# Graph attention layer: one unit in eight turned by VectorE blocks and a DRAM scratch instead of by TensorE

### Which function is being tuned?

```python
# B, N, D, H = 8, 1024, 384, 12; head dimension 32; fp32 throughout
h = jnp.maximum(_layernorm(x), 0.0)
q = split_heads(h @ Wq + bq); k = split_heads(h @ Wk + bk); v = split_heads(h @ Wv + bv)
scores = jnp.einsum('bhqd,bhkd->bhqk', q, k) / sqrt(32) + beta * adj[:, None]
scores = jnp.where(adj[:, None] > 0, scores, -9e15)
probs = jax.nn.softmax(scores, axis=-1)
out = x + merge_heads(jnp.einsum('bhqk,bhkd->bhqd', probs, v))
```

### What does the change do?

Unit 1 of each eight is no longer turned by TensorE. VectorE transposes it in blocks of 32x32 into a new tile `blocks`, Sync stores `blocks` to a scratch tensor `turned` in DRAM with four DMAs and loads it back into the unit's `pT` slot with one. VectorE moves five halves of each eight units and ScalarE nine. The orders of all three engines are rewritten in periods of eight units, and TensorE's wait before a weighing also covers the fill. To make room, the masks are made in place: `adj` is loaded straight into the mask tile, and GpSimd works in halves of 512 columns through a temporary of half the size, which also holds the two `oT` tiles.

```diff
+SPILLED = 1
+DVE_HALVES = ((2, 1), (4, 0), (4, 1), (5, 0), (7, 1))
-        adj_t = sb("adj_t", [P, N])
+        blocks = sb("blocks", [P, N])
+        m_tmp = sb("m_tmp", [P, CW])
+        turned = nc.dram_tensor("turned", (P, NT, P), fp32, kind="Internal").ap()
 # Sync
+            def spill_blocks(n):
+                sp.wait_ge(blocks_done, n + 1)
+                if n > 0:
+                    sp.wait_ge(fill_ld, DMA * n)
+                for b in range(GH):
+                    sp.dma_start(turned.rearrange("(i c) k n -> i (c k) n", c=GH)[:, :, HD * b:HD * (b + 1)],
+                                 blocks[HD * b:HD * (b + 1), :].rearrange("i (a j) -> i a j", j=HD)).then_inc(spill_st, DMA)
+            def fill_turned(n):
+                slot, s = turned_to(GROUP_UNITS * n + SPILLED)
+                sp.wait_ge(spill_st, DMA * GH * (n + 1))
+                ...
+                sp.dma_start(pT[slot][:, :, s], turned).then_inc(fill_ld, DMA)
+            spill_and_fill(3)
             relay_sums(0)
+            spill_and_fill(4)
             store(sp, 0, out_st)
 ...
 # GpSimd, for each half of a mask tile
-                nc.gpsimd.tensor_scalar(m[:], adj_t[:], 0.0, MASKED, ALU.is_le, ALU.mult).then_inc(m_part, 1)
-                nc.gpsimd.tensor_scalar(adj_t[:], adj_t[:], nbeta[:, 0:1], None, ALU.mult).then_inc(m_part, 1)
-                nc.gpsimd.tensor_tensor(m[:], m[:], adj_t[:], ALU.add).then_inc(m_done, 1)
+                    nc.gpsimd.tensor_scalar(m_tmp[:], m[:, cols], 0.0, MASKED, ALU.is_le, ALU.mult).then_inc(m_part, 1)
+                    nc.gpsimd.tensor_scalar(m[:, cols], m[:, cols], nbeta[:, 0:1], None, ALU.mult).then_inc(m_part, 1)
+                    nc.gpsimd.tensor_tensor(m[:, cols], m[:, cols], m_tmp[:], ALU.add).then_inc(m_done if half else m_part, 1)
 # VectorE
+            def turn_probs(u):
+                n = u // GROUP_UNITS
+                dve.wait_ge(exp_done, u + 1)
+                if n > 0:
+                    dve.wait_ge(spill_st, DMA * GH * n)
+                nc.vector.transpose(blocks[:].rearrange("p (c k j) -> p c k j", c=GH, k=NT),
+                                    prob[u % P_SLOTS][:].rearrange("p (k i c) -> p c k i", i=HD, c=GH)).then_inc(blocks_done, 1)
+            for n in range(GROUPS):
+                u = GROUP_UNITS * n
+                turn_probs(u + SPILLED)
+                masked_max(u + 4)
+                masked_max(u + 5)
+                move_pt(u + 2, 1)
+                masked_max(u + 6)
+                masked_max(u + 7)
+                ...
+                move_pt(u + 4, 0)
+                masked_max_of(u + 8)
+                ...
+                move_pt(u + 4, 1)
+                move_pt(u + 5, 0)
+                masked_max_of(u + 9)
+                masked_max_of(u + 10)
+                move_pt(u + 7, 1)
+                masked_max_of(u + 11)
 # TensorE
+            for n in range(GROUPS):
+                u = GROUP_UNITS * n
+                scores(u + 3)
+                ...
+                scores(u + 4)
+                turn_probs(u, 1)
+                ...
+                    weigh_values(n - 1, 0)
+                scores(u + 5)
+                turn_probs(u + 2, 0)
+                turn_probs(u + 2, 1)
+                turn_probs(u + 3, 0)
+                scores(u + 6)
+                scores(u + 7)
+                turn_probs(u + 3, 1)
+                turn_probs(u + 4, 0)
+                turn_probs(u + 4, 1)
+                scores_of(u + 8)
+                ...
+                    weigh_values(n - 1, 1)
+                scores_of(u + 9)
+                turn_probs(u + 5, 0)
+                turn_probs(u + 5, 1)
+                turn_probs(u + 6, 0)
+                scores_of(u + 10)
+                turn_probs(u + 6, 1)
+                turn_probs(u + 7, 0)
+                ...
+                turn_probs(u + 7, 1)
+                if n < GROUPS - 1:
+                    turn_probs(u + 8, 0)
 # ScalarE
+            for n in range(GROUPS):
+                u = GROUP_UNITS * n
+                exponentials(u + 5)
+                move(u + 3, 1)
+                exponentials(u + 6)
+                exponentials(u + 7)
+                exponentials_of(u + 8)
+                ...
+                move(u + 5, 1)
+                move(u + 6, 0)
+                move(u + 6, 1)
+                move(u + 7, 0)
+                exponentials_of(u + 9)
+                move(u + 8, 0)
+                exponentials_of(u + 10)
+                move(u + 8, 1)
+                exponentials_of(u + 11)
+                move(u + 10, 0)
+                exponentials_of(u + 12)
+                move(u + 11, 0)
```

More of the change, by code:

```diff
@@ L98, in turned_to, with spilled, by_dve, last_move @@
     return (t // PAIR * H + h) % T_SLOTS, s
[L101 to L152, removed]
+def spilled(u):
+    return u % GROUP_UNITS == SPILLED
+def by_dve(u, half):
+    return (u % GROUP_UNITS, half) in DVE_HALVES
+TURNED = [(u, half) for u in range(UNITS) for half in range(2) if not spilled(u)]
+TURN = {turned: i for i, turned in enumerate(TURNED)}
+def last_move(units, half, dve):
+    done = [turned for turned in TURNED if turned[0] < units and turned[1] == half and by_dve(*turned) == dve]
+    return move_number(*done[-1])
+def move_number(u, half):
+    return sum(by_dve(*turned) == by_dve(u, half) for turned in TURNED[:TURN[u, half] + 1])
 def gnn_layer_kernel(nc, x, adj, Wq, bq, Wk, bk, Wv, bv, beta, out):
@@ L187, in gnn_layer_kernel @@
         rinv, r_block = ([sb(f"{n}{i}", [P, GH, NG, PAIR]) for i in range(2)] for n in ("rinv", "r_block"))
-        oT = [sb(f"oT{i}", [P, PAIR, P]) for i in range(2)]
+        m_tmp = sb("m_tmp", [P, CW])
+        oT = [m_tmp[:, PAIR * P * i:PAIR * P * (i + 1)].rearrange("p (s n) -> p s n", s=PAIR) for i in range(2)]
         o_sb = sb("o_sb", [P, NG, PAIR * P])
@@ L269, in gnn_layer_kernel @@
         v_copied, v_biased = sem("v_copied"), sem("v_biased")
-        adj_early_ld, adj_ld = sem("adj_early_ld"), sem("adj_ld")
+        adj_early_ld, adj_ld = sem("adj_early_ld"), [sem(f"adj_ld{i}") for i in range(PAIR)]
         m_set = sem("m_set")
@@ L276, in gnn_layer_kernel @@
         exp_done = sem("exp_done")
-        t_done = [sem(f"t_done{i}") for i in range(2)]
-        first_by_dve, first_by_act, second_moved = sem("first_by_dve"), sem("first_by_act"), sem("second_moved")
+        t_done = sem("t_done")
+        moved_by_dve, moved_by_act = sem("moved_by_dve"), sem("moved_by_act")
+        blocks_done, spill_st, fill_ld = sem("blocks_done"), sem("spill_st"), sem("fill_ld")
         pv_done = sem("pv_done")
@@ L361, in _, with spill_and_fill @@
                     stack_k(c, j)
-            sp.wait_ge(kq_lo, BLOCK_ORDER.index((Q0, KC - 1)) + 1)
-            for j in range(GH):
-                stack_q0(sp, KC - 1, j)
+            def spill_blocks(n):
[8 more added lines that the diff above has]
+                sp.wait_ge(spill_st, DMA * GH * (n + 1))
+                if n < 2:
+                    for j in range(GH):
+                        sp.wait_ge(st_k[KC - 1 if n else 0][j], STACKED)
+                else:
+                    sp.wait_ge(pv_done, n - 1)
+                sp.dma_start(pT[slot][:, :, s], turned).then_inc(fill_ld, DMA)
+            def spill_and_fill(n):
+                spill_blocks(n)
+                fill_turned(n)
+            sp.wait_ge(kq_lo, BLOCK_ORDER.index((Q0, KC - 1)) + 1)
+            spill_blocks(0)
+            stack_q0(sp, KC - 1, 0)
+            stack_q0(sp, KC - 1, 1)
+            fill_turned(0)
+            stack_q0(sp, KC - 1, 2)
+            stack_q0(sp, KC - 1, 3)
             def stack_q1(j):
@@ L369, in stack_q1, with relay_sums @@
                                  q_stage[HD * j:HD * (j + 1), :, b]).then_inc(st_q1[j], DMA)
-            def relay_sums(i):
+            def relay_sums(i, first=0, stop=GH):
                 here = slice(0, BATCHES[i][1] - BATCHES[i][0])
@@ L376, in relay_sums @@
                     sp.wait_ge(o_scaled, BATCHES[i - 2][1])
-                for j in range(GH):
+                for j in range(first, stop):
                     for b in range(GH):
@@ L389, in _ @@
                 stack_q1(j)
+                if j == 0:
+                    spill_blocks(5)
+                if j == 1:
+                    fill_turned(5)
             load_x_res(sp, 1, xr_ld)
+            spill_and_fill(6)
             relay_sums(1)
+            spill_and_fill(7)
             store(sp, 1, out_st)
+            spill_and_fill(8)
             load_x_res(sp, 2, xr_ld)
+            spill_and_fill(9)
             relay_sums(2)
+            spill_and_fill(10)
             store(sp, 2, out_st)
-            relay_sums(PAIRS - 1)
+            spill_blocks(11)
+            relay_sums(PAIRS - 1, 0, 2)
+            fill_turned(11)
+            relay_sums(PAIRS - 1, 2, GH)
             sp.wait_ge(x_added, 1)
@@ L413, in load_adj @@
             def load_adj(t):
```

(143 more changed lines are left out.)

31 lines of the change are left out of this document (20 added, 11 removed).

### Where does the old version spend its time?

One profiled execution on the slowest core, in us unless ns is written; L12 is line 12 of the kernel. 1 busy time (PEld: TensorE's weight loads), 2 busy tenths in 40 slices (PEclk: granted clock), 3 DMA queues, 4 the chain that ended last, 5 costly groups with the idle time before them and its releaser, 6 DMA issues.

```text
span 232.7 us, 5577 instructions; the slowest of 8 cores (231.2 to 232.7 us)
## 1 busy us (share of the span) xinstructions
PE 226.6 (97%) x2048; PEld 182.8 (79%) x2048; DVE 195.2 (84%) x352; ACT 187.0 (80%) x342; POOL 99.8 (43%) x91
## 2 busy tenths in 40 slices
PE   7989999999999999999999999999999999999994
PEld 7967889988877887778877787778877788777883
DVE  2878993758889998998989989899898998989952
ACT  2456320469999999999999999999999999999970
POOL 2113599980269207859700194893000001405060
PEclk9999999999999999999999999999999999999999
DMA  6999399889530300020337954002230000133011
GB/s 133 243 293 199 96 240 244 186 204 232 131 60 7 93 0 3 2 94 1 92 58 154 211 104 112 4 3 37 45 56 4 0 4 2 25 45 70 5 25 45
DMA packets 32567, 20.73 MB, mean 89 GB/s; under 512 B 24662, under 2 KB 28252, under 8 KB 32540
## 3 DMA queue, kind: packets, MB, share of 16 engines
q1 hardware_dynamic: 30572, 15.13, 30.2%
q0 software_dynamic: 1968, 5.25, 8.4%
HBM read 9.31 MB, written 1.57 MB: 47 GB/s over the span
## 4 chain that ended last, share of the span: by engine, by line
PE 91%; DMA 4%; SPq 2%; DVE 0%; issue 0%; ACT 0%; DVEq 0%
PE ps_t L955 38%; PE ps_s L929 19%; PE ps_o L979 18%; PE ps_s L883 6%; DMA w_raw<-in_L_gnn_Wk 4%; PE ps_o L883 3%; PE ps_t L912 3%; PE ps_o L912 3%; PE ps_s L991 2%; SPq L331 1%; DVE x_res L807 0%; PE ps_t L850 0%; SPq L335 0%; ACT wk L515 0%; SPq L342 0%
## 5 line engine op out<-in xcount | busy, mean ns | idle before, releaser
L747 DVE CUSTOM_DVE_ANT_0 prob<-ps_s,mask 128x1024 f32<-128x1024 f32 x96 | 115.2, 1212 | 5.7 <-PE ps_s L929 5.7
L575 ACT ACTIVATE prob<-prob,nmax 128x1024 f32<-128x1024 f32 x96 | 111.1, 1168 | 10.9 <-DVE nmax L747 10.9
L955 PEld LDWEIGHTS ps_t<-ident,prob 128*128 128x128 f32 x768 | 86.6, 141 | 15.8 <-ACT prob L575 8.2
L955 PE MATMUL ps_t<-ident,prob 128*128 128x128 f32 x768 | 97.0, 274 | 0.0
L587 ACT COPY pT<-ps_t 128x512 f32<-128x512 f32 x120 | 65.5, 592 | 7.7 <-PE ps_t L955 7.7
L929 PE MATMUL ps_s<-ks,qs 96*128 96x512 f32 x192 | 62.3, 425 | 0.0
L761 DVE COPY pT<-ps_t 128x512 f32<-128x512 f32 x72 | 49.7, 690 | 13.3 <-PE ps_t L955 10.7
L979 PE MATMUL ps_o<-pT,v 128*32 128x256 f32 x704 | 42.5, 382 | 0.1
L488 POOL TENSOR_SCALAR mask<-adj_t 128x1024 f32<-128x1024 f32 x6 | 21.8, 3640 | 35.0 <-DVE nmax L747 28.0
L979 PEld LDWEIGHTS ps_o<-pT,v 128*32 128x32 f32 x704 | 20.8, 109 | 19.2 <-issue 4.4
L929 PEld LDWEIGHTS ps_s<-ks,qs 96*128 96x128 f32 x192 | 30.8, 190 | 2.3
(11 more groups left out here) (75 smaller groups left out, 159.7 us busy)
## 6 DMA issues: line engine op xcount, KB each, us to landing
ks<-k_stage SPq DMA_DIRECT2D x36, 128.0 KB, 4.7
adj_t<-in_adj POOLq DMA_DIRECT2D x6, 512.0 KB, 4.1
qs<-xb SPq DMA_DIRECT2D x12, 192.0 KB, 4.1
qs<-xb POOLq DMA_DIRECT2D x24, 64.0 KB, 4.0
x_res<-in_x SPq DMA_DIRECT2D x36, 32.0 KB, 2.4
out<-x_res SPq DMA_DIRECT2D x36, 32.0 KB, 1.7
mask<-in_adj SPq DMA_DIRECT2D x2, 512.0 KB, 10.6
xb<-in_x SPq DMA_DIRECT2D x4, 192.0 KB, 3.9
```

Source lines behind the costliest of these rows:

```text
L575: nc.scalar.activation(p[:], p[:], ACT.Exp, bias=nmax[pair % 2][:, s, h:h + 1], scale=-1.0, accum_out=rsum[pair % 2][:, h % GH, h // GH, s ...
L747: nc.vector.tensor_tensor_reduce(out=prob[u % P_SLOTS][:], in0=ps_s[:, b:b + 2, :], in1=mask[t % (2 * PAIR)][:].rearrange("p (a n) -> p a ...
L955: last = nc.tensor.transpose(ps_t[T_BANK[u, half]][:, 0, P * k:P * (k + 1)], prob[u % P_SLOTS][:, cols], ident[:])
```

### What were the times without the change?

| | before |
|---|---|
| time, median of 2 runs | 234.67 us (234.59 to 234.74) |
| the profiled execution | 234.49 us, span 232.7 us |
| TensorE matmul busy | 226.6 us (97%) |
| VectorE busy | 195.2 us (84%) |
| ScalarE busy | 187.0 us (80%) |
| GpSimd busy | 99.8 us (43%) |
| chain that ended last | TensorE 91%, DMA 4% |
| granted TensorE clock | 0.997 to 1.0 on all cores |
| hardware DMA queue | 30572 packets, 15.13 MB, 30.2% of 16 engines |

### Faster or slower?

The edit cost 17.4% of the run time.

The changed kernel takes 275.43 us (273.63 to 278.01, 11 runs) against 234.47 us (233.79 to 256.0, 10 runs) for the kernel before, measured beside it: a ratio of 1.1741, with a 95% interval of 1.1703 to 1.1779. It is slower by about 41 us, outside the forecast range. In a few executions, such as the one of 256.0 us, the cores of one die run at a lower granted clock and longer; the ratios leave these out.

The account below looks back on a forecast made before the run. VectorE was to become the limit at about 14.2 us a period, against 14.76 before: at best 6.7 us saved, 228.0 us. Allowing about half the gain for remaining idle time and late turns gave 231 us, range 226.5 to 240.5.

Parts of the forecast that it names:

- TensorE's saving (0.98 us in a period): Main loop: taking one unit's eight turns off TensorE saves 8 x 0.123 us, so it could do a period in 13.8 us.
- The size of the block transpose: VectorE's 128x1024 block transpose: estimated at 1.18 us, bringing VectorE to about 14.2 us a period.
- the strongest way to a slower kernel: VectorE's block transpose reads every fourth element and takes 2.3 us; kernel near 241 us. Slower by over 2%: chance 0.23.
- the 6.7 us that the forecast began from: Twelve periods, with VectorE the limit at about 14.2 us: at best 0.56 us saved a period, giving 228.0 us.
- the 0.6 us more a period: With the block transpose at 2.3 us, VectorE would work 15.3 us a period, 0.6 over today.
- the trip is off the path: Way through DRAM: stores, fill and issue take about 11 us, against some 15 from transpose to the first weighing wanting the unit.
- a few fills late by 1 to 3 us: Sync's queue also holds relays, stores and stacking, so fills can come late in three or four periods, 1 to 3 us each.
- The masks in place cost nothing that anyone waits for: GpSimd: making the masks in place costs it nothing that anyone waits for.

### Why was the prediction wrong?

In this part a trip is the turned unit's way through DRAM, once in each period of eight units: four stores of 128 KB and, when they have landed, a fill of 512 KB. A visit is one of TensorE's weighings, two in a period. A relay is 16 small DMAs that carry row sums between groups of partitions, and stacking DMAs (twelve for each half) bring queries to where the scores read them. All of these but the visits go through Sync's queue. Periods are counted from 0.

The main cause of the 41 us is the trips, which were judged to be off the path. With those of periods 2 to 11 left out, and the new orders, block transposes and masks kept, the kernel took 249.43 us in place of 275.43: 26 us. The traces show how: each trip occupies Sync's one in-order queue, waits included, and what stands behind it comes late. That the queue is a cause is shown by a run that only freed it elsewhere, with each relay as one DMA (13.4 us less). How the 26 us divide between time on the queue and bytes in flight is not shown: no run sent the trips through another queue.

**TensorE's saving (0.98 us in a period) was there, and bought nothing.** Eight turns less in a period left TensorE at 15.59 of 16 us. VectorE was the limit, as foreseen, but at the level of the old period.

**The size of the block transpose was wrong.** From 256 elements in 0.445 us and 512 in 0.69 I had put 1.18 us on 1024, which gave VectorE 14.2 us of work in a period. It took 2.17. With the elements read side by side (and only two trips) it took 1.24, and the period was 14.07 us; as the change has it, reading every fourth element (a step of 16 bytes), it was 14.8. So the estimate was right for the operation and wrong for the access pattern. The doubling had been named as the strongest way to a slower kernel. It did cost VectorE's whole gain, the 6.7 us that the forecast began from, but not the 0.6 us more a period that went with it, 241 us: the undisturbed period stayed at 14.8 to 14.9 us, where the sum said 15.3. The page "SBUF — State Buffer" of the Trainium skill, section "Door 1: The DMA port swizzle", says that SBUF has lines of 16 bytes and that each access that crosses to a new line pays a penalty; by that rule every element read here pays, and these two runs agree, at 2.17 against 1.24 us. The same section gives 4 fp32 values as how far one can stride for free; a step of exactly 4 was not free here, and the measurement decides.

**The step that failed is that the trip is off the path, with 11 us of work against 15 us of slack and at worst a few fills late by 1 to 3 us.** The parts were sized right: the stores landed in 3.4 us (4.7 was assumed) and the fill in 4.6 (4.1), and an undisturbed trip took about 10 us, from the first store at 216.20 us to the fill's landing, 4.6 us behind its issue at 221.60. Even the late fills came much as named: TensorE waited for one four times, 2.6, 1.0, 1.2 and 5.1 us, 9.9 us in all, though the sum of the forecast had no term for them. What was missing is that the trip does not only have to be in time itself. Sync waits for the transpose, issues four stores (3.0 us), waits for them to land, and issues the fill, with nothing else going out meanwhile in nine of the twelve periods. The queue's own waits (us in total, times, longest), in the kernel after and then in the kernel before:

```profile
SPq L352 <- DMA turned<-blocks: 29.0, 10, 3.9
SPq L340 <- DVE blocks L801: 14.4, 3, 9.7
...
SPq L338 <- DMA pT<-turned: 9.6, 2, 8.1
```

```profile
SPq L379 <- DVE rinv L770: 40.1, 3, 26.6
```

Before the change Sync stood ready for the row sums for 40.1 us, its longest wait. That slack is gone (2.9 us are left of it), and 29.0 us go to waits for its own stores. The rest of its work slid late, and the loss appeared at others' doors, in five places. For the first of them, ScalarE's late query block before the change and then after:

```profile
64.81 0.69 ACT L565 ACTIVATE xb<-ps_o,nbq 128x512 f32<-128x512 f32 x1
```

```profile
69.70 0.69 ACT L590 ACTIVATE xb<-ps_o,nbq 128x512 f32<-128x512 f32 x1 [10.46 <-DMA qs<-xb]
```

- Before the first visit (10 us). The last six stacking DMAs of the first half's queries went out from 62.95 to 66.8 us, behind four stores and a fill, where the whole stack was out at 62.4 before. They landed at 69.6. ScalarE, whose new order asks for them earlier, stood 10.5 us, and TensorE and VectorE stood with it. Before the change it took the same step, its late query block, without waiting at 64.81 us, so the stack had landed by then. At least 69.70 - 64.81 = 4.9 us of the wait are therefore the later landing, and the rest is asking earlier. But with only two trips and ScalarE asking as late as before, the first weighing waited instead (9.1 us), and the kernel was 1.5 us faster by the medians than with only two trips.
- Period 3. The fill of period 2 went out at 98.87 us, half a microsecond behind two mask loads of 512 KB, and landed after 8.7 us in place of 4.6; TensorE waited 2.6 us. With the stores written as rows of 4 KB the fill went out at 93.39, ahead of the loads at 95.34, and there was no wait.
- Period 5. The trip and the stacking of the second half's queries share the queue, and the mask loads fall into it; TensorE waited 6.1 us for a stack. With the trip of this period alone left out the kernel took 269.0 us, 6.4 less, and TensorE still waited 4.6 us.
- Period 7. The relay of row sums, issued behind the trip of period 6, held the output buffer; VectorE idled for 3.9 us. With each relay as one DMA in place of 16 this stall was gone, and the kernel took 261.99 us, 13.4 less.
- The end. The fill of the last period went out between two halves of a relay, at 256.68 us; TensorE waited 5.1 us.

**Small packets were the rival cause.** With the same stores as rows of 4 KB the kernel took 259.2 us, 16.2 less. It does not stand alone, since freeing the queue of relays, with the stores' small packets kept, gave 13.4. And the run with long rows also shortened each trip's hold on the queue, from 6.1 to 4.1 us, so its gain is not that of the packets alone. The page "DMA: Bandwidth & Descriptors" of the Trainium skill, section "Specifications", gives 512 bytes as the least transfer for full rate; the trace agrees in direction, as stores of 128-byte pieces landed in 3.4 us and of 4 KB pieces in 2.2.

**"The masks in place cost nothing that anyone waits for" was wrong in its reach.** GpSimd's own work on the masks was indeed not waited for: behind the last of it, at 172.4 us, GpSimd stood idle for 14.5 us until a relay landed. But where the old kernel loaded `adj` ahead into a tile of its own, one tile at a time (at 111.07 and 142.03 us), the new one loads two tiles at once when both masks are free (98.33 and 146.46 us), and these bursts met the fill in period 3 and the stacks in period 5. With ten of the twelve trips left out they cost next to nothing: 155.6 us from first to last visit against 154.5. The masks were not undone alone, so their share is not separated.

**Each stall costs more than its length, as the clock falls.** TensorE idled for 10.2 us up to 71.0 us, and its granted clock then read 0.50, the lower of its two levels (1.2 GHz of 2.4). The columns are the stretch in us and its length; busy time and count of TensorE, weight load, VectorE, ScalarE and GpSimd; the granted clock; DMA share and GB/s:

```profile
60.00:64.00 4.00, 0.80 (x6) 0.47 (x4) 2.12 (x4) 0.00 (x0) 1.27 (x1) 1.00 0.37 96
64.00:68.00 4.00, 0.00 (x0) 0.00 (x0) 0.00 (x0) 0.00 (x0) 0.00 (x0) 0.59 0.86 203
68.00:72.00 4.00, 0.99 (x5) 1.02 (x6) 0.00 (x0) 2.14 (x4) 1.47 (x2) 0.50 0.09 28
```

Twelve turns behind that wait took 2.79 us, where twelve take 1.47 otherwise, and the 128 matmuls of the last weighing, behind the wait of 5.1 us, took 6.25 where they took 3.70 before. The prediction had no term for it, as the clock had been full throughout.

What stays open: of the 15 us that remain with only two trips, 10.5 lie before the first visit and 3.3 in the tail. The first trip was not taken away, so its part in the first stall is known only in part: with its stores as rows of 4 KB TensorE's wait there was 7.5 us in place of 10.2.

### What carries over to other kernels?

A DMA round trip must be judged by what stands behind it in its queue, waits for its own landing included, and not only by whether it comes back in time. Cost an operation from a row with the same access pattern, not only the same operation and type. Where one engine has 7% of slack and the change hands it work, expect the gain to vanish unless that work is measured.

### What did the runs show of the hardware that was not expected?

- VectorE's block transpose of 128x1024 fp32 from SBUF took 2.17 us with a step of four elements on the input and 1.24 us without; the order of the output was the same.
- What a DMA issue costs Sync's queue does not follow its bytes: a fill of 512 KB took 0.56 to 0.61 us, a relay of 16 DMAs of 0.8 KB 10.7 to 11.2 us, 0.67 to 0.70 each. For the stores the pieces mattered: four of 128 KB took some 3.0 us in pieces of 128 bytes and mostly 1.7 to 1.9 us in rows of 4 KB.
- The fills of 512 KB landed in 4.0 to 8.7 us in the same kernel, at its slowest beside two loads of 512 KB.
- A wait of 5.1 us of TensorE was followed by a stretch at half the granted clock (0.50), and so was one of 10.2 us. With each relay as one DMA, a wait of 3.3 us before the last weighing was followed by its 128 matmuls in 3.70 us, as before the change.
